# A graph layer's scatter loop: six VectorE instructions a quad in place of eight

## The diff under test

VectorE now makes the selection matrix of a quad in one instruction of 1024 columns (its four chunks of nodes together) behind the quad's first add, and the outer product of a quad in one of 528 columns behind its third add. Before, each was made in two halves, and one of the four stood behind every add. The outer product now waits for both halves of `back` two quads earlier, and raises `rhs_ready` by two at once. The arithmetic is the same.

```diff
+                def outer_quad(t0, qi, q):
+
+                    dve.wait_ge(r_ready, q0 + (qi + 1))
+                    dve.wait_ge(back_done, p0 + 2 * (qi - 2) + 2)
+                    nc.vector.tensor_tensor(
+                        rhs[:, q % 2], rq[:, q % GQ, :, 0:C1].unsqueeze(3).to_broadcast([P, QT, C1, HALVES]),
+                        wa[:, ds(t0, QT), :].unsqueeze(2).to_broadcast([P, QT, C1, HALVES]),
+                        ALU.mult).then_inc(rhs_ready, 2)
...
                         for t in range(QT):
                             add(at[t], qi, q, t, first and q == 0)
-                            if t % HT == 0 and t // HT < outers:
-                                outer(t0 + 2 * QT, qi + 2, q + 2, t // HT, HT if outers == 2 else 1)
-                            if t % HT == 1 and not last:
-                                one_hot(qi + GQ, q, range(t - 1, t + 1))
+                            if outers == 2 and t == HT:
+                                outer_quad(t0 + 2 * QT, qi + 2, q + 2)
+                            if outers == 1 and t == 0:
+                                outer(t0 + 2 * QT, qi + 2, q + 2, 0, 1)
+                            if t == 0 and not last:
+                                one_hot(qi + GQ, q)
```

## The program it belongs to

```python
h = jnp.maximum(_layernorm(x, axis=-1), 0.0)                      # 500 nodes, 256 features
# inside the layer, for 16500 edges sorted by dst:
layer_input = jax.nn.relu(_bn(h))
msg = jax.nn.relu(_bn(layer_input[node_in] @ w1 + b1))            # 64 features, gathered by src
kern = jax.nn.relu(edge_input @ kw1 + kb1) @ kw2 + kb2            # 128 -> 32 -> 65 * 64
kern = kern.reshape(-1, H + 1, H)
msg = jnp.einsum('ejk,ek->ej', kern[:, 1:, :], msg) + kern[:, 0, :]
update = jax.ops.segment_sum(msg * edge_weight[:, None], node_out, num_segments=N)
out = _bn(jax.nn.relu(_bn(update)) @ w2 + b2)
x = x + out
```

## The kernel as it stood

| what | value |
|---|---|
| median of 3 runs | 126.29 us (125.54 to 127.77) |
| profiled execution, its span | 125.36 us, 123.5 us |
| busy: TensorE, VectorE, GpSimd, ScalarE | 108.6, 92.2, 74.8, 61.0 us |
| add, 140 columns (L708) x129 | 296 ns each |
| outer product (L684), 264 columns x64; 132 columns x1 | 431 ns; 289 ns |
| selection matrix (L669), 512 columns x56 | 418 ns |
| first add of the last quad in three groups in a row | at 70.35, 81.02 and 91.74 us |

### Profiler output for the unedited kernel

The page is one execution under the profiler, slowest core; times in us unless marked ns, Lnnn a source line. Parts: engine busy times, 40 slices in busy tenths (PEclk is TensorE's granted clock), DMA queues, the critical chain, the costliest instruction groups (busy, mean ns, idle before and its releaser), DMA issues.

```text
span 123.5 us, 4824 instructions
## 1 busy us (share of the span) xinstructions
PE 108.6 (88%) x1655; PEld 89.5 (72%) x1655; DVE 92.2 (75%) x319; ACT 61.0 (49%) x213; POOL 74.8 (61%) x83
## 2 busy tenths in 40 slices
PE   6970799799998999999799999968999999997940
PEld 2420423686997799799779979957899899994910
DVE  6447967749896996999699699879969969674210
ACT  5953727997285356646338536743243333422020
POOL 8905700188877887887788877877887887600000
PEclk9997559999999999999999999999999999999999
DMA  3998796482995397786159751211221121200203
GB/s 104 325 282 153 209 418 208 120 328 69 203 350 193 73 327 233 171 293 247 45 127 395 135 141 52 60 43 43 56 54 49 49 65 45 61 11 0 80 14 96
DMA packets 6589, 18.30 MB, mean 148 GB/s; under 512 B 1509, under 2 KB 2149, under 8 KB 5923
## 3 DMA queue, kind: packets, MB, share of 16 engines
q1 hardware_dynamic: 3088, 10.92, 25.3%
q0 software_dynamic: 2816, 6.23, 21.1%
q10 hardware_dynamic: 658, 0.82, 2.3%
HBM read 19.16 MB, written 1.02 MB: 163 GB/s over the span
## 4 chain that ended last, share of the span: by engine, by line
PE 45%; DMA 19%; POOL 11%; issue 9%; DVE 7%; ACT 4%; DVEq 2%; ACTq 1%; POOLq 0%
PE pa L996 16%; DMA sg<-m_table,gidx 10%; POOL sg L385 10%; PE pf L963 9%; PE pr L926 7%; DMA tile_i<-in_tile_dst 6%; DVE am L708 4%; PE pr L832 4%; PE pa L999 4%; DMA m_table<-mtab 3%; PE pa L874 2%; PE pf L867 2%; DVE rhs L684 1%; PE pr L918 1%; POOL srcb L332 1%
## 5 line engine op out<-in xcount | busy, mean ns | idle before, releaser
L385 POOL DMA_INDIRECT sg<-m_table,gidx x61 | 63.0, 1033 | 27.3 <-issue 15.2
L485 ACT ACTIVATE sm<-pf,par 128x64 f32<-128x64 f32 x128 | 29.8, 317 | 40.3 <-PE pf L963 39.8
L708 DVE TENSOR_TENSOR am<-am,pa 128x140 f32 x129 | 38.2, 296 | 13.8 <-PE pa L999 7.4
L684 DVE TENSOR_TENSOR rhs<-rq,wa 128x264 f32<-128x264 f32 (+1 forms) x65 | 27.7, 429 | 1.1 <-ACT rq L471 1.1
L963 PEld LDWEIGHTS pf<-m,oh 125*128 125x128 bf16 x768 | 26.1, 100 | 3.3 <-issue 2.2
L963 PE MATMUL pf<-m,oh 125*128 125x64 bf16 x768 | 27.7, 193 | 0.8 <-DVE oh L669 0.8
L669 DVE TENSOR_TENSOR oh<-srcb,nid 125x512 bf16<-125x512 f16 (+1 forms) x60 | 26.1, 436 | 0.1
L996 PE MATMUL pa<-rhs,sg 128*128 128x132 f32 x130 | 22.5, 295 | 2.2 <-DMA sg<-m_table,gidx 1.2
L996 PE MATMUL pa<-rhs,sm 128*128 128x132 f32 x128 | 22.3, 297 | 0.6 <-ACT sm L485 0.3
L996 PEld LDWEIGHTS pa<-rhs,sg 128*128 128x128 f32 x130 | 17.1, 190 | 6.4 <-issue 4.7
L999 PEld LDWEIGHTS pa<-wsel,rq 128*128 128x128 f32 x130 | 19.7, 190 | 0.0
(11 more groups left out here) (114 smaller groups left out, 76.5 us busy)
## 6 DMA issues: line engine op xcount, KB each, us to landing
ea<-in_ea_t SPq DMA_DIRECT2D x5, 1024.0 KB, 5.3
ea<-in_ea_t SPq DMA_DIRECT2D x6, 512.0 KB, 5.9
srcb<-in_src_row POOLq DMA_DIRECT2D x3, 512.0 KB, 5.0
sg<-m_table,gidx POOLq DMA_INDIRECT x61
kbd<-in_kmat SPq DMA_DIRECT2D x3, 288.0 KB
srcb<-in_src_row POOLq DMA_DIRECT2D x2, 256.0 KB, 7.3
xs<-in_x SPq DMA_DIRECT2D x1, 448.0 KB
m_table<-mtab ACTq DMA_DIRECT2D x1, 448.0 KB
```

The source lines that it names most:

```text
L385: pool.indirect_dma_start(out=sg[:, slot, t, :], out_offset=None, in_=table, in_offset=bass.IndirectOffsetOnAxis(ap=gidx[:, t0 + t:t0 + t ...
L485: ins = nc.scalar.activation(sm[:, pq, t, b, :], pf[:, pq, t * H:(t + 1) * H], ACT.Copy, scale=par[:, ds(tile + t, 1), b])
L684: nc.vector.tensor_tensor(rhs[:, q % 2, at], rq[:, q % GQ, at, 0:C1].unsqueeze(3).to_broadcast([P, tiles, C1, HALVES]), wa[:, ds(t0 + h * ...
L708: nc.vector.tensor_tensor(win, win, got.rearrange("p (c a) -> p c a", a=HALVES), ALU.add).then_inc(added, 1)
```

## A guess before measuring

VectorE was taken to set the pace, its quad growing 0.46 to 2.68 us; over some 24 quads 11 us, less 1 to 2 us of other waits, gave +9.7 us: 136.0 us, range 132.0 to 139.0.

## Timing with the edit

Change in run time: +6.6%.

| | before | after |
|---|---|---|
| median of 6 runs | 127.03 us (125.54 to 128.56) | 134.53 us (133.55 to 136.92) |
| profiled execution's span | 123.5 us | 132.0 us |
| busy: TensorE, VectorE, GpSimd | 108.6, 92.2, 74.8 us | 110.8, 92.5, 71.9 us |

The ratio after to before is 1.0662, with a 95% interval of 1.0583 to 1.0742; on the 126.29 us of before that is 8.4 us.

What follows compares the result with a forecast made beforehand.

Steps and rivals of the forecast that it cites:

- VectorE sets the pace of the loop: Between about 38 and 85 us VectorE sets the pace, and TensorE's messages wait for its adds of two quads before.
- Two fixed costs saved, 0.14 us a quad: On VectorE, two fewer instructions a quad remove their fixed cost, saving about 0.14 us a quad.
- Two neighbouring pairs cost 0.6 us a quad: On VectorE, back-to-back adds start 0.51 us apart instead of 0.22, so two pairs cost 0.6 us a quad.
- The sum, +9.7 us: Over some 24 quads 11 us, less 1 to 2 us where VectorE waits for gathers and TensorE: +9.7 us.
- The way to no slowdown: Back-to-back adds' waits overlap under load: quad 2.06 us, time about 125 us; chances: same 0.04, faster 0.02.

## Afterwards

### Why the prediction was right, and which sizes were off

The main cause is the order that six instructions force. Each add into the accumulator waits until the add before it has landed. With eight instructions a quad (four tiles, so four adds) something else stood between any two adds of the loop, and an add held VectorE for about 0.22 us; with six, four adds have only two other instructions between them, so that two pairs a quad are neighbours, and a neighbour starts 0.44 us after the add before it. That is shown three ways. With the wait between neighbours taken away (the results of the odd tiles added into a small tile that nothing reads), neighbours started 0.21 us apart and the changed kernel's typical time fell from 134.31 to 125.80 us, with before at 126.02. With the order alone and all eight instructions kept, the kernel took 139.19 us. With one pair a quad in place of two, and one instruction saved, it took 131.05.

Point by point:

- **VectorE sets the pace of the loop.** Right for the kernel after, only half right for the one before. There the chain of waits that ended last, between 38 and 85 us, lies for 27.2% on the gathers' transfers, for 15.2% on GpSimd, which issues them, for 21.4% on TensorE's products of messages and outer products, and for 4.8% on the adds; it comes to VectorE only from 74 us on. And when VectorE's quad was cut to 2.06 us, nothing became faster. So the engines were nearly level, and the change made VectorE the slowest: in the kernel after, the adds are 25.9% of that stretch.
- **Two fixed costs saved, 0.14 us a quad.** Nearly right. The starts behind the two long instructions come after 0.63 and 0.60 us; the halves stood at 0.34 and 0.33 each. The saving is twice 0.34 and twice 0.33 less 1.23, or 0.11 us. The Trainium skill, VectorE: DVE Perf Modes, in the section on the TRN2 errata for SBUF-source ops, says that a fixed latency is paid between instructions, once for a large tile and again for each small one; the trace agrees, with 692 ns for 1024 columns against twice 418 for 512.
- **Two neighbouring pairs cost 0.6 us a quad.** The mechanism was right and this size was off. It was taken from the tail of the kernel before, where adds follow each other 0.51 and 0.44 us apart in turn, and the larger step was used for both pairs. The tail's chain of waits shows one of each:

```profile
109.79 0.02 DVEq L703
...
109.86 0.06 DVEq L708
...
109.96 0.31 DVE am L708
...
110.30 0.05 DVEq L708
...
110.40 0.31 DVE am L708
```

The longer step goes to an add that also waits for a half of TensorE's products, and it has one more piece on VectorE's queue, at the line of the wait for the add before (L703). The second adds of the change's pairs are such adds too. In the kernel after they start 0.50 to 0.52 us after their neighbour in the first and the last group, which the program writes out ahead of the loop and behind it; but in the six groups of the loop, 38 of the 40 pairs outside the groups' idle stretches stand 0.43 to 0.45 apart. So the tail's larger step was right for the tail and too large for the loop. At 0.44 a pair costs 0.22 us, both 0.44, and the quad is 2.56 and not 2.68 us. (2.68 is 0.48 above the 2.20 of before; the prediction went on with 0.46.)

- **The sum, +9.7 us.** It was put at 11 us for 24 quads, less 1 to 2 us that VectorE's other waits would take up. Those 24 quads lost 6.35 us in the trace: 0.36 us each makes 8.6, and 2.3 were taken up. A part of that is seen: the quad that holds a group's idle stretch grew only from 3.49 to 3.61 us in the middle groups, as one of its pairs falls into that stretch. A group was put at 12.5 us and took 11.7. That the sum still came near the 8.4 us of the ratio is in part luck: between the two profiled executions 1.67 us lie before the first add, where the kernels don't differ, and no trace shows where the other executions began their adds.
- **The way to no slowdown, at about 125 us: the waits overlap under load.** They don't, as the steps of 0.44 us in the loop show. What this rival said of the rest was sound: with the wait gone the quad took 2.06 us on VectorE and the fastest run 125.23 us, and the chain of waits there lies on TensorE and the gathers' transfers.

That six instructions are better than eight is what a rule of the Trainium skill would have said. VectorE: DVE Perf Modes, Rules for kernel authors: "Minimize op *count*, not sems", and the section "The DRAIN you can't avoid" has it of a semaphore behind each instruction that it "costs nothing extra here". Here the measurement decides the other way. A wait for the instruction right before it makes a start come 0.44 us after the last and not 0.21, and the kernel with the fewer instructions is 6.6% slower.

A rival that fell: that TensorE suffers because the outer products are handed over later. With its halves made behind the quad's third and fourth add, and no two adds of the loop neighbours, the kernel took 126.25 us, 1.0011 of before (0.9954 to 1.0067); there the first half still came earlier than in the changed kernel. The run without the wait kept the joined outer product in its place and was as fast as before, so the hand-over costs nothing there either. The long instructions aren't the cost, as that run kept both, and the order alone, without any long instruction, was the slowest of all.

Not tried: why the step between neighbouring adds is longer in the groups that are written out than in the loop; and whether the time goes with the wait itself or with the tile that two neighbours share, as the run without the wait took away both.

### What to carry to other kernels

Before joining instructions on the engine that sets the pace, count what stands between two links of a dependent chain on it: an instruction in that gap hides the wait for the first link's landing, and joining it away brings the wait into the open. Here joining two halves saved 0.04 to 0.06 us and each pair of adds that it left as neighbours cost 0.22. To gain by joining, the chain has to be cut too, for instance with a second accumulator (no run here had one whose sums were used); and even then only down to the next engine's pace, which here was as good as reached already.

### What was not expected of the hardware

- VectorE's idle stretch in each group is put down in the timeline mostly to TensorE, but the chain of the kernel after names VectorE's own queue there, at the line (L700) that loads 17 window positions into registers, and time that it puts down to no other engine ("issue"):

```profile
73.61 0.49 DVEq L700
74.09 0.90 issue
```

The stretch took 1.04 to 1.21 us in the trace of before, 1.06 to 1.57 after, mostly 1.3 with the order alone and with the outer products late, and mostly 1.5 with the selection matrix alone joined. The seven of the kernel after come to 8.7 us and the seven of before to 8.2, so they are not what the change lost. No run took the register loads away, so that these are the cause is not shown.
- With the wait between neighbouring adds taken away, an add that follows an add starts 0.21 us after it, about the same distance as any other instruction after an add: two adds in a row cost nothing extra by themselves.
